# The third lora factor's high and low parts, made earlier on ACT and DVE

**Profiler page.** The page is one execution under the profiler, slowest core; times in us unless marked ns, Lnnn a source line. Parts: engine busy times, 40 slices in busy tenths (PEclk is TensorE's granted clock), DMA queues, the critical chain, the costliest instruction groups (busy, mean ns, idle before and its releaser), DMA issues.

```text
span 1353.3 us, 19574 instructions
## 1 busy us (share of the span) xinstructions
PE 1324.0 (98%) x7017; PEld 876.9 (65%) x7017; DVE 747.2 (55%) x1954; ACT 518.7 (38%) x992; POOL 287.0 (21%) x315
## 2 busy tenths in 40 slices
PE   5999999999999999999999999999999999999999
PEld 4788888888887653333333333334778888788886
DVE  6442634434356778888899999984622322322212
ACT  4322222212212135777777777776211211112111
POOL 1111142133124111333322122112011111111111
PEclk9899999999999999999999999999999999999999
DMA  6120113244013411432335344346660010200100
GB/s 213 63 76 36 62 30 115 93 190 144 1 49 83 101 39 27 72 56 53 56 58 74 73 126 67 56 117 209 210 220 0 35 60 0 93 1 0 62 1 31
DMA packets 95648, 103.28 MB, mean 76 GB/s; under 512 B 50640, under 2 KB 58832, under 8 KB 94784
## 3 DMA queue, kind: packets, MB, share of 16 engines
q1 hardware_dynamic: 92112, 101.68, 27.8%
q10 hardware_dynamic: 3440, 0.36, 0.2%
HBM read 67.08 MB, written 34.41 MB: 75 GB/s over the span
## 4 chain that ended last, share of the span: by engine, by line
PE 90%; DVE 6%; issue 3%; ACT 0%; DMA 0%; POOL 0%; POOLq 0%; DVEq 0%; ACTq 0%
PE psum L1869 18%; PE psum L1209 18%; PE psum L1185 9%; PE psum L1843 9%; PE psum L1753 9%; PE psum L1732 8%; PE psum L826 8%; PE psum L463 4%; PE psum L1467 3%; DVE masked_scores L847 2%; PE psum L340 1%; DVE rowmax L841 1%; PE psum L475 1%; PE psum L254 1%; PE psum L244 1%
## 5 line engine op out<-in xcount | busy, mean ns | idle before, releaser
L1902 ACT ACTIVATE probs<-psum 128x512 f32<-128x512 f32 (+1 forms) x608 | 304.6, 585 | 84.6 <-PE psum L1732 81.5
L847 DVE CUSTOM_DVE_ANT_0 masked_scores<-psum,mask 128x128 bf16<-128x128 f32 (+3 forms) x512 | 231.7, 483 | 37.8 <-PE psum L826 34.4
L826 PE MATMUL psum<-k_stack,q_stack 96*128 96x512 bf16 (+3 forms) x768 | 227.7, 328 | 4.9 <-DVE rowmax L847 2.2
L1732 PE MATMUL psum<-q_stack,k_stack 98*128 98x512 bf16 (+1 forms) x608 | 219.5, 371 | 0.3 <-ACT probs L1902 0.3
L841 DVE TENSOR_REDUCE rowmax<-psum 128x1 f32<-128x512 f32 x256 | 175.5, 686 | 5.7 <-PE psum L826 4.9
L1753 PE MATMUL psum<-probs,v_ones 128*32 128x512 f32 (+3 forms) x1536 | 150.6, 494 | 0.9 <-DMA v_ones<-values 0.5
L1686 POOL TENSOR_SCALAR_AFFINE_SELECT probs<-probs 128x512 f32<-128x512 f32 x128 | 82.0, 641 | 312.0 <-ACT probs L1902 312.0
L2075 DVE SCALAR_TENSOR_TENSOR ffn_hid<-ffn_hid,psum 128x512 f32<-128x512 f32 (+1 forms) x44 | 30.2, 686 | 188.0 <-ACT ffn_hid L1936 188.0
L1732 PEld LDWEIGHTS psum<-q_stack,k_stack 98*128 98x128 bf16 x608 | 56.9, 97 | 114.9 <-ACT probs L1902 81.6
L826 PEld LDWEIGHTS psum<-k_stack,q_stack 96*128 96x128 bf16 x768 | 72.2, 98 | 89.6 <-issue 18.6
L1692 POOL TENSOR_TENSOR ffn_hidL<-ffn_hid,ffn_hidH 128x512 fp32r<-128x512 f32 (+1 forms) x44 | 56.8, 1292 | 336.6 <-ACT ffn_hidH L1942 336.6
(11 more groups left out here) (157 smaller groups left out, 2570.5 us busy)
## 6 DMA issues: line engine op xcount, KB each, us to landing
q_stack<-q_parts SPq DMA_DIRECT2D x90, 128.0 KB, 4.5
q_parts<-parts SPq DMA_DIRECT2D x48, 128.0 KB, 1.8
ffn_x<-L_attn_x SPq DMA_DIRECT2D x4, 1024.0 KB, 6.1
ffn_res<-L_attn_x SPq DMA_DIRECT2D x4, 1024.0 KB, 8.4
x<-ffn_res SPq DMA_DIRECT2D x16, 256.0 KB, 2.1
context<-ctx_out SPq DMA_DIRECT2D x64, 64.0 KB, 2.6
o_res<-x SPq DMA_DIRECT2D x4, 1024.0 KB, 6.5
ctx_sb<-context SPq DMA_DIRECT2D x16, 256.0 KB, 6.6
```

Source lines behind the costliest of these rows:

```text
L826: self.nc.tensor.matmul(self.psum[:, bank, self.columns(n)], self.q[g % SLOTS][0:SROWS, hh, P * qt:P * qt + P], self.k[g % SLOTS][0:SROWS, ...
L847: self.nc.vector.tensor_tensor_reduce(out=self.unused[:, n % plan.SRING, 0:keys], in0=scores, in1=self.mask[:, BANK - keys:BANK], scale=1. ...
L1732: nc.tensor.matmul(st_tile(g, n), k[slot][0:MROWS, P * kt:P * kt + P], q[slot][0:MROWS, hh:hh + together, q0:q0 + w], start=True, stop=Tru ...
L1902: nc.scalar.activation(probs_tile(g, u)[:, hh:hh + together, 0:units[u][2]], st_tile(g, a), ACT.Exp, scale=DH ** -0.5).then_inc(st_free, 1)
```

**Timings so far.**

| what | before |
|---|---|
| time, median of 3 runs | 1357.65 us (1356.95 to 1357.89) |
| the profiled execution, its own time | 1355.36 us |
| its span | 1353.3 us |
| PE busy | 1324.0 us (98%) |
| DVE busy | 747.2 us (55%) |
| ACT busy | 518.7 us (38%) |
| chain that ended last: PE, DVE, issue | 90%, 6%, 3% |

**Computes.**

```python
def _matmul_lora(x, w, a, b, scale=1.0):
    out = jnp.einsum('bsd,hd->bsh', x, w)
    out = out + jnp.einsum('bsr,hr->bsh', jnp.einsum('bsd,rd->bsr', x, a), b) * scale
    return out
gate = _matmul_lora(x, gate_w, gate_a, gate_b)
up = _matmul_lora(x, up_w, up_a, up_b)
hidden = jax.nn.silu(gate) * up
out = _matmul_lora(hidden, down_w, down_a, down_b)
...
x = x + 0.5 * _L0_ffn_ref(_layernorm(x, axis=-1), ...)
x = x + _L0_attn_ref(_layernorm(x, axis=-1), ...)
x = x + 0.5 * _L0_ffn_ref(_layernorm(x, axis=-1), ...)
```

**Change tried.** ACT makes the third factor's two high parts right behind the second's, instead of at place 1 of the first chunk, behind the cuts of jobs 10 and 11. DVE makes its low part at place 0.5, behind the low parts of up's last merge and ahead of the first gated values, instead of at place 1.

```diff
@@ def scalar(act)
         merge.stack_a_high(act, 1)
+        merge.stack_a_high(act, 2)
 
         def turn(t, at):
@@
-            if (t, at) == (0, 1):
-                merge.stack_a_high(act, 2)
             if t and at in (15, 16):
@@ def vector(dve)
                 heads.rest_of(dve, n)
                 heads.last_part(dve, n)
+            if (t, at) == (0, 0.5):
+                merge.stack_a_low(dve, 2)
             if at % 1:
                 return
@@
-            if (t, at) == (0, 1):
-                merge.stack_a_low(dve, 2)
             if t + 1 < NGROUP:
```

**Estimate beforehand.** The prediction saw TensorE waiting, not working, where the change acts: 2.05 us from the removed wait plus 1.3 us from full clock gave 3.35 us, so 1354.3 us, range 1353.2 to 1356.1.

**After the run.** Run time stayed within half a per cent, down by 0.19%.

| what | before | after |
|---|---|---|
| time, median of 22 runs | 1356.93 us (1355.34 to 1358.91) | 1354.24 us (1353.02 to 1355.91) |
| ratio | | 0.9981, 95% interval 0.9974 to 0.9987 |
| the profiled execution, its own time | 1355.36 us | 1353.03 us |
| its span | 1353.3 us | 1351.0 us |
| PE busy | 1324.0 us | 1321.1 us |

What follows compares the result with a forecast made beforehand.

Steps and rivals of the forecast that it cites:

- The wait goes: Ahead of the first down merge: moving ACT's high copies into its idle time removes TensorE's whole 2.22 us wait at 31.56 us.
- the term of 2.05 us: On ACT, the hidden cast and first down cut follow about 2.05 us earlier; this is the gain if the clock falls.
- The clock stays up: In the down merges: full clock instead of 0.50 for 4.28 us of PE work, about 1.3 us of it on the path.
- both terms: Earlier cast and cut on ACT, 2.05 us, plus full clock in the down merges, 1.3 us: 3.35 us.
- two cases: Down merges: clock stays full, gain 3.35 us; or clock falls all the same, gain 2.05 us.
- how the prediction saw the kernel becoming slower: Waits between merges let the clock fall later, into a dozen dense products, costing 2.8 us, for 1358.4 us; slower 0.03.
- That the gain stays to the end: Behind the down merges: PE is dense to the end, so the 3.35 us gain stays.

**Why the prediction was right, and where it was not.**

The main cause of the measured outcome is the place of ACT's two high copies of the third lora factor. Made late, they held up its low part, on which the down merges wait (TensorE adding this factor's product to down's weights); TensorE stood 2.22 us at 31.56 us, and behind that its granted clock was 0.50. Made early, they let the second down merge start 1.94 us earlier (34.57 against 36.51 us), and the stretch from there to the dense products of the second chunk of the hidden width, at a clock of 1.00, took 3.28 us instead of 4.62 us. With ACT's copies alone moved, and DVE left as it was, the kernel took 1352.99 us against 1356.25 us, ratio 0.9980 (0.9970 to 0.9989): all of the gain that the times can show. With DVE's low part alone moved it took 1358.46 us, ratio 1.0014, since DVE then stood 4.25 us for ACT's copies with other work behind it, and the dense products began 2.0 us later.

The predicted time, 1354.3 us, and the measured one, 1354.24 us, agree more closely than the steps do; that closeness is luck.

- **The wait goes.** Foreseen: ACT's copies fit into its 2.20 us of idle time, up's cuts begin near 25.0 us, up's last low part ends near 28.1 us, the third factor near 29.7 us, the first lora low part near 31.1 us. The trace: 25.17, 28.28, 29.89 and, with the two lora low parts between 30.64 and 31.93 us, in time for a first down merge at 31.48 us, without idle time ahead of it. This step held. What was to follow 2.05 us earlier, ACT's cast of the hidden values and its cut of the first down merge, came 1.74 and 1.93 us earlier. Nor was all of the wait saved: TensorE stood 1.74 us ahead of the second down merge, where it had stood 0.55 us, since the first merge's cuts on ACT and DVE, for which it waits, come behind the gated values on both engines. As the start of the second down merge the term of 2.05 us measured 1.94 us.
- **The clock stays up.** Foreseen: without the gap the down merges run at 1.00 instead of 0.50, worth 1.3 us. In the profiled execution this held: 1.00 from 31.5 to 40.9 us, 1.34 us less from the second down merge to the dense products, and 3.28 us gained there in all, against 3.35 us foreseen for both terms. The size of the clock's term was shown by itself: with eight useless matmuls in the gap of the kernel before and the factor as late as ever, the clock was 1.00 and the second chunk began 1.36 us earlier.
- **Where it missed: that the clock would stay up in every execution.** The prediction counted the 1.3 us in full, because TensorE had been busy for only 2.37 of 4 us at 20 to 24 us and kept 1.00, in the one execution that was profiled. The change leaves that wait of 1.74 us, between a transpose of the lora factors and the second down merge, and the clock held in some executions only: in eight of 22 the mean clock was 0.999 or 1.000, with a median of 1353.60 us, 3.33 us under the 1356.93 us of before; in ten it was 0.997, with 1355.30 us, 1.63 us under. The prediction gave 3.35 and 2.05 us for these as two cases, one of which would be true; both are, and the median lies between. With six useless matmuls in that wait ten of ten executions were at 0.999 or 1.000, and the time was 1352.86 us, ratio 0.9974 (0.9964 to 0.9983). So filling this wait alone was enough to keep the clock. The kernel before kept 0.999 in only five of the 57 executions measured beside the experiments, at a median of 1355.44 us, 1.84 us above these eight; with the clock kept in both, then, the earlier merges alone were worth some 1.8 us, an estimate from few executions of separate runs. The Trainium skill, page "TensorE: Matmul & The Clock Gate", section "What's actually happening", says that the clock follows how busy TensorE was lately, and that what it counts over is "free-running", not started by the kernel; that would let one program fall on either side from one execution to the next. The 14 and eight of 22 agree with it; where in those 14 the clock fell no profile here shows. Two other traces show that the fall can come later and reach the dense products, which is how the prediction saw the kernel becoming slower, at 2.8 us for a dozen of them: with DVE's low part alone moved, and in the kernel before with the reloads of down's weights issued earlier, the first dozen took 3.05 and 3.39 us instead of 2.78. If that happens in the changed kernel, too, it would explain why its ten executions at 0.997 gained less than 2.05 us; this is not shown.
- **That the gain stays to the end** held as far as 987 us. There the profiled execution after waited 1.17 us for the second feed-forward's first down weights, and the one before 0.25 us, so that the spans differ by 2.3 us only. With these reloads issued earlier, without waiting for the attention's last stores to land, the wait was gone, and the kernel took 1353.45 us with the change and 1355.38 us without it, against 1356.93 us. As the kernel before gained by them as well (ratio 0.9990, 0.9981 to 0.9998), the 0.93 us is not shown to be a price of the change. Nor does the wait go by the lead alone: with DVE's low part alone moved TensorE came there 2.24 us later than in the kernel before and still waited 0.51 us. What the wait costs each kernel in the usual execution stays open.
- **The base was high.** The forecast was taken from 1357.65 us, the median of three runs; over 22 the kernel before has 1356.93 us. The 0.7 us made up for the gain that was taken too large, 3.35 us against about 2.6 to 2.7.

**What to carry to other kernels.**

Where an engine stands for a small operand, look for the idle time upstream into which its making fits, and move the producer; moving its consumer alone, on an engine that works in order, stops what stands behind it. Price a gap on TensorE twice, the wait itself and the work behind it at half clock; a few useless matmuls in the gap measure the second term alone, and may be worth keeping, which the times here do not settle. After a change that leaves shorter waits, look at the granted clock of all executions and not of the profiled one alone.

**What was not expected of the hardware.**

The changed kernel, one and the same program, had a mean granted clock of 0.997 in ten executions and of 0.999 or more in eight, and lost 1.7 us between them by the medians (1355.30 and 1353.60 us). It was not the total of waiting that told the kernels apart: with ACT's two copies moved and DVE left as it was TensorE waited 0.74 us and 1.19 us in place of one wait of 1.74 us, more in sum, and nine of ten executions stayed at 0.999 or above. Over all runs the count goes with TensorE's longest single wait between 31 and 41 us, as each kernel's profile shows it:

| longest wait there | kernels | executions at 0.999 or above |
|---|---|---|
| 3.70 us | DVE's low part alone moved | 0 of 10 |
| 2.22 us | before; before with the reloads earlier | 5 of 57; 0 of 11 |
| 1.74 us | changed; changed with the reloads earlier | 8 of 22; 2 of 8 |
| 1.19 us | ACT's copies alone moved; before with its gap filled | 9 of 10; 8 of 10 |
| 0.68 us | changed with its longest wait filled | 10 of 10 |

These are separate runs, with one profile for each kernel, and no length among them decides: at 1.74 us it went both ways.
